# A graph network on one Trainium2 core: six slots and earlier gathers in layer 0, the comparisons moved there, deeper rings in the node-row stage

**Profile.** One profiled execution on the slowest core, in us unless ns is written; L12 is line 12 of the kernel. 1 busy time (PEld: TensorE's weight loads), 2 busy tenths in 40 slices (PEclk: granted clock), 3 DMA queues, 4 the chain that ended last, 5 costly groups with the idle time before them and its releaser, 6 DMA issues. The chain is left out here.

```text
span 2243.3 us, 36842 instructions
## 1 busy us (share of the span) xinstructions
PE 1743.7 (78%) x9170; PEld 1442.8 (64%) x9170; DVE 1523.9 (68%) x4925; ACT 1038.7 (46%) x2746; POOL 1248.9 (56%) x1333
## 2 busy tenths in 40 slices
PE   2748788778555596998889655539999999999994
PEld 1326666667433475777667554537888888888884
DVE  2966767666478555775567666658788887777773
ACT  0004444444256732669046555535455555555552
POOL 0016777666467677667576354447776555445412
PEclk9978889898855699999999888869999999999997
DMA  2945666656554376875689556656676766777753
GB/s 65 326 159 175 199 200 203 195 189 198 151 120 107 94 201 131 97 86 155 200 93 95 68 178 185 192 167 215 215 230 227 229 223 182 177 195 188 188 182 98
DMA packets 203864, 380.14 MB, mean 169 GB/s; under 512 B 54892, under 2 KB 138910, under 8 KB 202570
## 3 DMA queue, kind: packets, MB, share of 16 engines
q0 software_dynamic: 65600, 127.71, 28.6%
q1 hardware_dynamic: 135786, 199.92, 28.3%
q10 hardware_dynamic: 2368, 51.20, 7.1%
HBM read 237.76 MB, written 196.67 MB: 194 GB/s over the span
## 5 line engine op out<-in xcount | busy, mean ns | idle before, releaser
L1494 PE MATMUL banks<-upd,wt 128*128 128x256 f32 x1568 | 373.1, 381 | 0.0
L1494 PEld LDWEIGHTS banks<-upd,wt 128*128 128x128 f32 x1568 | 300.0, 191 | 44.0 <-issue 0.3
L1421 POOL DMA_INDIRECT out<-big,first_dst x100 | 159.8, 1598 | 225.2 <-issue 129.3
L996 POOL DMA_INDIRECT own_rows<-projected,pidx x200 | 189.0, 945 | 106.9 <-PE banks L1070 45.0
L904 POOL DMA_INDIRECT meta<-node_table,gidx x200 | 198.2, 991 | 70.3 <-issue 60.6
L1433 ACT ACTIVATE h_m<-h_m,nmr_m,rstd_m 128x256 f32<-128x256 f32 x392 | 202.5, 593 | 0.4 <-DVE nmr_m L1575 0.4
L1580 DVE TENSOR_TENSOR xs<-banks,xs 128x512 f32<-128x512 f32 x196 | 134.5, 686 | 98.5 <-PE banks L1494 98.5
L1018 ACT ACTIVATE big<-summed_l 128x256 f32 (+1 forms) x200 | 81.5, 409 | 242.2 <-DVE summed_l L1115 242.2
L1061 PE MATMUL banks<-big,wt 128*128 (+1 forms) x800 | 191.1, 381 | 0.0
L1049 PE MATMUL banks<-wt,big 128*128 128x256 f32 x800 | 180.2, 385 | 12.9 <-DVE own_rows L1101 12.9
L720 PE MATMUL banks<-wt,hT 128*128 128x256 f32 x800 | 186.2, 386 | 0.0
(11 more groups left out here) (260 smaller groups left out, 4083.1 us busy)
## 6 DMA issues: line engine op xcount, KB each, us to landing
xs<-out SPq DMA_DIRECT2D x98, 512.0 KB
out<-xs SPq DMA_DIRECT2D x98, 512.0 KB, 3.3
out<-in_x ACTq DMA_DIRECT2D x50, 520.0 KB
projected<-own_rows SPq DMA_DIRECT2D x100, 256.0 KB, 3.9
out<-in_x ACTq DMA_DIRECT2D x24, 1000.0 KB
rows_f<-sorted_edges SPq DMA_DIRECT2D x50, 256.0 KB
summed_l<-dst_row SPq DMA_DIRECT2D x50, 256.0 KB
xrow<-sorted_edges SPq DMA_DIRECT2D x50, 256.0 KB, 3.6
```

What stands on the lines that cost most here:

```text
L996: g.indirect_dma_start(out=rows[:, 2 * q + u, :], out_offset=None, in_=m.projected, in_offset=bass.IndirectOffsetOnAxis(ap=m.pidx[:, 2 * c ...
L1421: g.indirect_dma_start(out=m.out, out_offset=bass.IndirectOffsetOnAxis(ap=m.first_dst[:, t:t + 1], axis=0), in_=rows[:, t, :], in_offset=N ...
L1494: last = pe.matmul(ps[:, 2 + b, n * D:n * D + D], hT[:, c % 2, 2 * b + n, kh * P:kh * P + P], m.upd[:, kh, :], start=False, stop=True, ski ...
```

**Starting point.**

| what | before |
|---|---|
| time, median of 3 | 2250.31 us (2248.34 to 2251.4) |
| profiled execution, its own time | 2244.99 us |
| its span in the trace | 2243.3 us |
| TensorE (PE) busy | 1743.7 us, 78% |
| VectorE (DVE) busy | 1523.9 us, 68% |
| ScalarE (ACT) busy | 1038.7 us, 46% |
| GpSimd (POOL) busy | 1248.9 us, 56% |
| mean rate of the DMA engines | 169 GB/s |
| adds of messages to the output (L1421), 100 | 1.598 us each |

**Task.**

```python
h = jnp.maximum(_layernorm(x, axis=-1), 0.0)
x = x + _L0_gnn_ref(h, src, dst, thetas, phis, gammas, betas)
h = jnp.maximum(_layernorm(x, axis=-1), 0.0)
x = x + _L1_gnn_ref(h, edge_index, edge_type_500, relation_emb, msg_w, msg_b, upd_w, upd_b, gate_w, gate_b)

# _L0_gnn_ref, three layers
xi = x[src]; xj = x[dst]
e = jax.nn.relu((xj - xi) @ thetas[l].T + xi @ phis[l].T)
agg = jax.ops.segment_max(e, src, num_segments=N)
agg = jnp.where(agg < -1e+30, 0.0, agg)
x = jax.nn.relu((agg - mu) * jax.lax.rsqrt(var + BN_EPS) * gammas[l] + betas[l])

# _L1_gnn_ref
m = clifford_linear(h_src * r_uv, msg_w, msg_b) * gate * norm
h_agg = jax.ops.segment_sum(m, dst, num_segments=num_nodes)
h_out = clifford_linear(h_hc + h_agg, upd_w, upd_b)
```

**Patch.** Layer 0 gets six slots of two tiles in place of four, the last two in the space of `m.same`, which is not in use yet, and GpSimd issues a chunk's gathers five chunks ahead of the scatter in place of three. The 100 comparisons of `first_in_group` leave layers 1 and 2, with their loads of keys; VectorE does them in layer 0 now, two tiles to a chunk, on 512 destinations loaded every second chunk. In the node-row stage the ring of loaded rows has eight places in place of four, in the space of `m.same`, the loads go out five chunks ahead in place of three, and TensorE fills three pairs of PSUM banks in turn in place of two. In the last stage `need` holds a count for every tile in place of one for every group of four, so GpSimd reads it and waits before each add. The declarations and waits of `first_in_group` in `layers` that fall away are not shown in full.

```diff
@@ -181,7 +181,7 @@
         m.gates = sb("gates", [P, TILES], F32)
         m.sums = sb("sums", [P, 2, 2, CHUNKS], F32)
         m.coef = sb("coef", [P, 3, 2], F32)
-        m.need = sb("need", [1, GROUPS], I32)
+        m.need = sb("need", [1, TILES], I32)
         m.first_dst = sb("first_dst", [P, TILES], I32)
         m.scale = sb("scale", [P, TILES], F32)
         m.src_info = m.meta[:, :, 0:4].bitcast(I32)
@@ -243,8 +243,8 @@
     dve_own, pool_own = sem("dve_own0"), sem("pool_own0")
     top_ready, top_ps, dst_out = sem("top_ready"), sem("top_ps"), sem("dst_out")
     top = m.big[0:TILES, 9500:9501]
-    tops = m.big[0:1, 9600:9600 + 4 * GROUPS].rearrange("p (w g) -> p w g", w=4)
-    topi = m.big[0:1, 9800:9800 + GROUPS].bitcast(I32)
+    tops = m.big[0:1, 9600:9600 + 4 * TILES].rearrange("p (w t) -> p w t", w=4)
+    topi = m.big[0:1, 10100:10100 + TILES].bitcast(I32)
     NEG = {(0, 3), (1, 2), (2, 3)}
     BLOCK = [[0, 1, 2, 3], [1, 0, 3, 2], [2, 3, 0, 1], [3, 2, 1, 0]]
 
@@ -508,10 +508,11 @@
 def rank_and_layer0(nc, m):
 
     sb, sem, ps = m.sb, m.sem, m.psum
-    SLOTS = 4
+    SLOTS = 6
     TS = 2 * SLOTS
-    row = [sb(f"row{j}", [P, SW], F32) for j in range(TS)]
-    xd = [sb(f"xd{j}", [P, D], F32) for j in range(TS)]
+    room = m.same[:, :].bitcast(F32)
+    row = [sb(f"row{j}", [P, SW], F32) if j < 8 else room[:, (j - 8) * SW:(j - 7) * SW] for j in range(TS)]
+    xd = [sb(f"xd{j}", [P, D], F32) if j < 8 else room[:, 4 * SW + (j - 8) * D:4 * SW + (j - 7) * D] for j in range(TS)]
     gi = [sb(f"gi{j}", [P, 2], I32) for j in range(TS)]
     place = [sb(f"place{j}", [P, 1], I32) for j in range(TS)]
     stats = sb("stats", [P, 4, 6], F32)
@@ -526,6 +527,12 @@
 
     junk = m.meta[:, :, :].rearrange("p t w -> p (t w)")[:, 0:3 * CW].bitcast(BF16).rearrange("p (n k) -> p n k", n=6)
     keys = sb("keys_of_chunk", [P, 2, CW], I32)
+    ends = sb("ends_r", [P, SLOTS // 2, GW], F32)
+    junk_e = sb("junk_e", [P, (GT + 1) * GT // 2 * P], BF16)
+    first_to = sb("first_to", [P, GW], BF16)
+    before = sb("before_r", [P, TILES], F32)
+    ends_in = [sem(f"ends_in{q}") for q in range(SLOTS // 2)]
+    compared = Signal(sem("compared"), 5)
     occ = sb("occ", [P, 2], F32)
     looked = sb("looked", [P, 2], F32)
     rankf = sb("rankf", [P, 2], F32)
@@ -546,7 +553,14 @@
                 sp.dma_start(keys[:, q % 2, :], bass.AP(tensor=m.keys.tensor, offset=c * CW, ap=[[0, P], [1, CW]]))\
                   .then_inc(keys_in[q], 16)
 
-            staged(sp, CHUNKS, SLOTS, (0, load_keys))
+            def load_ends(c, q, turn):
+
+                if q % 2 == 0:
+                    sp.wait_ge(compared.sem, compared.free(c, 5))
+                    sp.dma_start(ends[:, q // 2, :], bass.AP(tensor=m.dst_row.tensor, offset=c * CW, ap=[[0, P], [1, GW]]))\
+                      .then_inc(ends_in[q // 2], 16)
+
+            staged(sp, CHUNKS, SLOTS, (0, load_keys), (0, load_ends))
 
         @block.gpsimd
         def _(g):
@@ -572,7 +586,7 @@
                     g.indirect_dma_start(out=m.sorted, out_offset=bass.IndirectOffsetOnAxis(ap=place[j][:, 0:1], axis=0),
                                          in_=row[j][:, :], in_offset=None).then_inc(scattered[q], 16)
 
-            staged(g, CHUNKS, SLOTS, (0, scatter), (3, gather))
+            staged(g, CHUNKS, SLOTS, (0, scatter), (5, gather))
             for q in range(SLOTS):
                 g.wait_ge(scattered[q], len(range(q, CHUNKS, SLOTS)) * 32)
 
@@ -580,6 +594,9 @@
         def _(v):
             chain = Chain(v, dve_own)
             v.sem_inc(occ_done.sem, occ_done.ahead)
+            v.sem_inc(compared.sem, compared.ahead)
+            v.memset(first_to[:, 0:GW - P], 1.0)
+            chain(v.tensor_copy(first_to[:, GW - P:GW], m.earlier[:, 0, 0:P]))
             v.tensor_copy(run[:, :, :, :], m.base[:, :, :, :]).then_inc(run_ready, 1)
 
             def statistics(c, q, turn):
@@ -637,8 +654,23 @@
                 for u in range(2):
                     v.tensor_scalar(row[2 * q + u][:, C_E:C_E + D], ps[:, 2, u * D:u * D + D], 0.0, None, ALU.max).then_inc(row_ready, 1)
 
-            staged(v, CHUNKS, SLOTS, (0, finish), (1, count_equal), (2, statistics), (2, scales), (1, place_edges),
-                   chain=chain, counts=(0, 0, 1, 1, 0))
+            def first_in_group(c, q, turn):
+
+                v.wait_ge(ends_in[q // 2], (turn + 1) * 16)
+                v.wait_ge(compared.sem, compared.free(c, 2))
+                settle(v, m)
+                for u in (2 * (q % 2), 2 * (q % 2) + 1):
+                    t = c * 2 + u % 2
+                    to = u * (u + 1) // 2 * P
+                    last = v.scalar_tensor_tensor(junk_e[:, to:to + u * P + P], ends[:, q // 2, 0:u * P + P], m.numbers[:, bass.ds(t, 1), 1],
+                                                  first_to[:, GW - P - u * P:GW], ALU.is_equal, ALU.mult, accum_out=before[:, bass.ds(t, 1)])
+                last.then_inc(compared.sem, 1)
+
+            staged(v, CHUNKS, SLOTS, (0, finish), (1, count_equal), (2, statistics), (2, scales), (1, place_edges), (0, first_in_group),
+                   chain=chain, counts=(0, 0, 1, 1, 0, 0))
+            v.wait_ge(compared.sem, compared.done(CHUNKS - 1))
+            chain(v.tensor_scalar(before[:, :], before[:, :], 0.0, float(2 * N), ALU.is_gt, ALU.mult))
+            chain(v.tensor_tensor(m.first_dst[:, :], before[:, :], m.numbers[:, :, 1], ALU.add))
 
         @block.scalar
         def _(a):
@@ -964,15 +990,7 @@
                     sp.dma_start(m.projected[bass.ds(c * CW, CW), :].rearrange("(u p) k -> p u k", p=P),
                                  own[:, q, :, :]).then_inc(stored[n][q], 16)
 
-                def load_keys(c, q, turn):
-
-                    if q % 2 == 0:
-                        ahead_of = (q + 2 * n) % GT
-                        sp.wait_ge(compared[n].sem, compared[n].free(c, 3))
-                        sp.dma_start(keys[:, q // 2, :], bass.AP(tensor=m.dst_row.tensor, offset=c * P + (n * CHUNKS - ahead_of) * P,
-                                                                 ap=[[0, P], [1, GW]])).then_inc(keys_in[n][q // 2], 16)
-
-                staged(sp, CHUNKS, SLOTS, (2, load_keys), (0, store))
+                staged(sp, CHUNKS, SLOTS, (0, store))
 
         @block.gpsimd
         def _(g):
@@ -1115,22 +1128,7 @@
                     v.tensor_tensor(summed[:, q % 2, :, :], ps[:, SLOTS + q, :].rearrange("p (h e) -> p h e", h=2), maxima[:, q % 2, :, :],
                                     ALU.add).then_inc(sum_ready[n].sem, 1)
 
-                def first_in_group(c, q, turn):
-
-                    k, u = q // 2, (q + 2 * n) % GT
-                    to = u * (u + 1) // 2 * P
-                    v.wait_ge(keys_in[n][k], (turn + 1) * 16)
-                    v.wait_ge(compared[n].sem, compared[n].free(c, 3))
-                    settle(v, m)
-                    v.scalar_tensor_tensor(junk_k[:, to:to + u * P + P], keys[:, k, 0:u * P + P], m.numbers[:, bass.ds(c + n * CHUNKS, 1), 1],
-                                           first_to[:, GW - P - u * P:GW], ALU.is_equal, ALU.mult,
-                                           accum_out=before[:, bass.ds(c + n * CHUNKS, 1)]).then_inc(compared[n].sem, 1)
-
-                staged(v, CHUNKS, SLOTS, (0, first_in_group), (0, copy_rows))
-                v.wait_ge(compared[n].sem, compared[n].done(CHUNKS - 1))
-                if n == L - 2:
-                    chain(v.tensor_scalar(before[:, :], before[:, :], 0.0, float(2 * N), ALU.is_gt, ALU.mult))
-                    v.tensor_tensor(m.first_dst[:, :], before[:, :], m.numbers[:, :, 1], ALU.add)
+                staged(v, CHUNKS, SLOTS, (0, copy_rows))
                 chain(v.memset(maxima[:, 1, :, :], 0.0))
                 staged(v, CHUNKS, SLOTS, (0, scan), (0, add_own))
                 v.wait_ge(squared[n].sem, squared[n].done(CHUNKS - 1))
@@ -1148,7 +1146,9 @@
     sem = lambda n: m.sem(f"{n}_x")
     LD = 4
     XS = 4
-    xrow = sb("xrow", [P, LD, 2, D], F32)
+    XL = 8
+    PS = 3
+    xrow = m.same[:, :].bitcast(F32)[:, 0:XL * 2 * D].rearrange("p (q u k) -> p q u k", q=XL, u=2)
     x2 = sb("x2", [P, XS, 2, D], F32)
     base = sb("base_x", [P, LD, 2, D], F32)
     hrow = sb("hrow", [P, LD, 2, D], F32)
@@ -1173,17 +1173,17 @@
         @block.sync
         def _(sp):
             def load(c):
-                if c >= LD:
-                    sp.wait_ge(x2_ready, c - LD + 1)
-                sp.dma_start(xrow[:, c % LD, :, :], m.sorted[c * CW:c * CW + CW, C_X:C_X + D].rearrange("(u p) w -> p u w", p=P))\
-                  .then_inc(loaded[c % LD], 16)
+                if c >= XL:
+                    sp.wait_ge(x2_ready, c - XL + 1)
+                sp.dma_start(xrow[:, c % XL, :, :], m.sorted[c * CW:c * CW + CW, C_X:C_X + D].rearrange("(u p) w -> p u w", p=P))\
+                  .then_inc(loaded[c % XL], 16)
 
             def store(c):
                 sp.wait_ge(h_ready, c + 1)
```

(31 more changed lines are left out.)

**Effect.** The kernel after the change took 2189.8 us (median of 4, 2187.35 to 2190.79), against 2250.86 us before on the same chip (median of 4).

A forecast was written before the change was run, and what follows sets the result against it. The prediction took GpSimd's issues to bound layer 0, GpSimd's look-ups layers 1 and 2, and the ScalarE, TensorE and VectorE loop the node rows. 12 + 13 + 23 + 3 = 51 us, so 2250 - 51 = 2199 us, range 2178 to 2222.

The forecast's parts named there:

- 12 us in layer 0: Layer 0: gathering further ahead takes back only GpSimd's waits around the scatters, part being pipeline fill and tail; 12 us gained.
- 13 us in layers 1 and 2: Layers 1 and 2: with the comparisons gone, 13 us gained, since VectorE is not the limit there.
- 23 us in the node-row stage: Node-row stage: removing VectorE's 48.1 us of waits for the load exposes TensorE, so only 23 us is gained.
- 3 us at the end: Last stage: waiting tile by tile lets about two adds go earlier; 3 us gained, less the extra register loads.
- 1.25 us: Node-row stage: time the ring saves at each late load, between TensorE's products ending and the load letting VectorE start.
- 18 such occasions: Node-row stage: 48.1 us in waits of about 2.6 us, taken as 18 times the saving recurs.
- The third pair of PSUM banks: Node-row stage: a third bank does not shorten the loop through ScalarE's two steps, TensorE and VectorE.
- the bound of 24 us: Layers 1 and 2: at most 24 us gained, as the gathers waited 24.1 us for the stores.
- GpSimd's pace: Layer 0: GpSimd's gathers and scatters, about 1 us each with 0.3 us between, set the pace; its issue work stays.
- the comparisons fit into VectorE's waits: Layer 0: two comparisons a chunk, 0.55 us each plus a 0.08 us read, fit into VectorE's 2.3 us wait.
- The strongest counter-case of the prediction: Layer 0: comparisons lengthen VectorE's turn beyond GpSimd's; 1.2 us a chunk costs 60 us, ending near 2260 us; slower 0.04.

**Why the prediction was right, and where its terms were off.**

The prediction called the change faster, 2199 us with a range of 2178 to 2222 us; 2189.8 us was measured. It summed four terms: 12 us in layer 0, 13 us in layers 1 and 2, 23 us in the node-row stage, 3 us at the end. The traces show 4.3, 20.2, 28.4 and 4.7 us. The sum came out better than its terms: layer 0 gave 8 us less than counted, the other three 14 us more.

**The main cause is the load of the node rows, which came too late.** With only the ring of eight places and loads five chunks ahead put into the kernel before, the time fell from 2238.39 to 2211.3 us, and the node-row stage took 191.4 us, as with the whole change (192.2 us). The second part, of nearly the same size, is the pair of six slots and moved comparisons (of each tile's destinations with those of its group): together they took the kernel down by 25.5 us, 17 to 19 us of it in layers 1 and 2, which the comparisons left, and 5 to 8 us in layer 0. The count for each tile gave 5.0 us. The three add up to 57.6 us, of the 61.1 us that the whole change gave on its own chip.

**The node-row stage: the load was the cause, but about half of the gain came by a way that the prediction does not have.** The prediction said that removing the wait for the load only exposes TensorE, which is ready 1.25 us earlier, and made 18 such occasions out of 48.1 us of waiting: 23 us. VectorE's additions stand in pairs, before and after. From the fifth addition to the 49th, 22 pairs, a pair took 8.03 us on average before and 6.74 us after, and 22 times the difference is 28.3 us, the whole gain of the stage. But the 1.25 us was read at a moment when TensorE ran at its upper clock. At most pairs of the kernel before it did not:

```profile
1371.45 1.92 PE L1253 MATMUL banks<-ident,big 128*128 128x128 f32 x8
...
1373.61 0.69 DVE L1289 TENSOR_TENSOR x<-banks,xrow 128x512 f32<-128x512 f32 x1 [2.68 <-DMA xrow<-sorted_edges]
```

The eight products took 1.92 us at a granted clock of 0.50, in place of 1.05 us at 1.00, and ended 0.24 us before the addition: here the load hid little. The products took 1.7 to 1.9 us at 17 of 23 pairs before, and at 16 of these the addition began 0.03 to 0.81 us behind them; only at the six pairs with fast products was it 1.29 to 1.58 us. With the loads early the gap is 0.04 us. Beyond that, the gaps of the 23 pairs add up to 14 us. That is my estimate of what the early loads alone could bring at the clock of before; the sum's 23 us counted each wait as if it were one beside fast products. The other half came, by the same estimate, with the clock. After, 19 of the 23 pairs had fast products:

```profile
1322.74 1.91 PE L1253 MATMUL banks<-ident,big 128*128 128x128 f32 x8
...
1324.70 0.69 DVE L1289 TENSOR_TENSOR x<-banks,same 128x512 f32<-128x512 f32 x1 [2.83 <-PE banks L1253]
...
1331.27 0.69 DVE L1289 TENSOR_TENSOR x<-banks,same 128x512 f32<-128x512 f32 x1 [1.34 <-PE banks L1253]
...
1333.89 0.69 DVE L1289 TENSOR_TENSOR x<-banks,same 128x512 f32<-128x512 f32 x1
...
1337.84 0.69 DVE L1289 TENSOR_TENSOR x<-banks,same 128x512 f32<-128x512 f32 x1 [1.34 <-PE banks L1253]
```

A pair with fast products takes 6.57 us (1331.27 to 1337.84). The one with slow products took 8.06 us (from an addition at 1316.64 to that at 1324.70), as long as a pair of the kernel before, with no load waited for. So that the term came near the measured gain is in part luck. The clock's rise goes with the ring: the mean granted clock of the stage was 0.90 with the ring, alone or in the whole change, and 0.78 to 0.81 in all six kernels without it. What sets it was not tried. A load of 256 KB took 3.6 us from issue to landing in the kernel before and 3.5 us after: the ring did not make it faster, it only started it earlier.

**The third pair of PSUM banks, said to shorten nothing, shortened nothing**: alone it left the kernel at 2238.08 us against 2238.39 us, because TensorE waits there for ScalarE's features (79.7 us before), not for free banks.

**Layers 1 and 2: the bound of 24 us held, the share of it too small.** The prediction gave at most 24 us, GpSimd's two waits for the stores, and counted 13 us, about TensorE's 12.9 us behind VectorE. What starts the gathers, though, is the last store, and that follows VectorE's last copy. Before, VectorE's last copy of layer 2 began at 1119.6 us, 4.4 us after TensorE's last product had begun, since it worked through comparisons in order; after, the two begin 0.4 us apart (1095.5 and 1095.1 us). GpSimd's wait for the stores fell from 20.3 to 9.5 us in layer 2, and from 3.7 us to nothing in layer 1, where the look-ups now set the end. These, which the prediction took to stay, also spread over 98.6 us in place of 101.5 us. Up to the first gather, layer 1 took 6.3 us less, and from there to that of layer 2 another 13.3 us. With only the comparisons moved, these layers took 490.3 us, against 506 to 508 us in the kernels beside it: the move of the comparisons is the cause.

**Layer 0: GpSimd's pace was right, that the comparisons fit into VectorE's waits was wrong, and with it the term.** The prediction let VectorE's 2.3 us of waiting a chunk swallow 1.3 us of comparisons. Moved alone, with four slots of loaded rows, they lengthened layer 0 to 495.8 us from 462 to 466 us and made the kernel 8.5 us slower: GpSimd waited 62.3 us for VectorE's rows while VectorE waited 108.3 us for GpSimd's gathers. So VectorE waited because GpSimd had been let go late by VectorE itself, and work added there delays the next gathers. The strongest counter-case of the prediction, that they lengthen VectorE's turn, named the right danger, and its 1.2 us a chunk came to 0.6 to 0.7 us. With six slots the gathers run two chunks further ahead and the loop hardly binds: with slots and comparisons GpSimd waited 9.9 us for rows, and layer 0 took 458.0 us. The slots alone are worth 13 to 17 us (449.5 us), as the waits said, and the comparisons then still cost 8.5 us: GpSimd's issues summed to 303.3 us in place of 294.9 us. That is the missing part of the 12 us, of which the whole change gave 4.3.

**The end: two adds earlier, as counted.** Before, eight adds ran after the last stores, from 2216.25 to 2234.48 us in two groups of four; after, six, from 2162.58 us:

```profile
2162.58 1.55 POOL L1421 DMA_INDIRECT out<-big,first_dst  x1 [25.93 <-SPq L1395]
2164.44 1.55 POOL L1421 DMA_INDIRECT out<-big,first_dst  x1 [0.31 <-issue]
2169.73 1.55 POOL L1421 DMA_INDIRECT out<-big,first_dst  x1 [3.74 <-issue]
...
2175.30 1.55 POOL L1421 DMA_INDIRECT out<-big,first_dst  x1 [0.30 <-issue]
```

Two adds with the gaps before them are 3.7 us (2 x 1.86); the reads of the count add nothing that these gaps show. The prediction counted 3 us. The stage fell by 4.7 us, and by the change of the count alone the kernel fell by 5.0 us.

**What to carry to other kernels.**

Idle time of an engine that works in order is room for new work only if nobody waits for what it does next; here VectorE idled 117 us in layer 0, and 49 us of added work still lengthened the stage by 30 to 33 us, until the gathers ran far enough ahead to open the loop. Two changes that share a loop must be priced together: the slots alone gave 18.6 us, the comparisons alone cost 8.5 us, together they gave 25.5 us. When a late transfer hides a second chain nearly as long, look at many periods and not at one, and at the granted clock in each: the 1.25 us read at one addition held at 6 of 23 pairs, and about half of the gain goes by the estimate to TensorE's running at its upper clock more often.

**What the runs showed of the hardware.**

TensorE's granted clock can cost a stage in which TensorE is far from always busy. In the node-row stage TensorE was busy half of the time, and the clock of 0.50 or 1.00 under eight products (1.92 or 1.05 us) made a pair of chunks take 8.06 or 6.57 us.

An indirect DMA's issue on GpSimd can grow with what VectorE does beside it. With the comparisons in layer 0 its 300 issues took 298.8 us (comparisons moved alone), 301.0 us (whole change) and 303.3 us (slots and comparisons), without them 293.0 to 294.9 us. The timeline of the kernel after shows one such issue beside a comparison:

```profile
390.52 0.95 POOL L579 DMA_INDIRECT same<-in_x,gi  x1 [0.30 <-issue]
...
391.77 1.18 POOL L579 DMA_INDIRECT same<-in_x,gi  x1 [0.30 <-issue]
...
392.05 0.75 DVE L665 SCALAR_TENSOR_TENSOR junk_e<-ends_r,numbers,first_to 128x512 bf16<-128x512 f32 x1
```

The issue that has the 512-wide comparison beside it took 1.18 us, the one before it 0.95 us. It is not alone: of the gathers of layer 0 in this kernel, the 14 that overlap a 512-wide comparison by more than 0.3 us took 1.16 us on average, the 29 that overlap one of 128 or 256 took 0.95 to 0.96 us, and the 107 beside neither these nor the comparisons of sources (L624) 0.98 us. Scatters grow too, beside the older comparisons of sources: 39 of them took 1.10 us, and 57 beside no comparison 0.99 us. So part of the growth is that issues now fall beside other work of VectorE. The Trainium skill describes an exclusive lock on a pair of SBUF ports that VectorE and GpSimd share ("SBUF — State Buffer", section "Who interferes with whom"); it counts copies, casts and tensor_scalar among the operations that can take it, and says that one with two SBUF inputs contends only with a GpSimd instruction that reads. The comparison is none of the first three and has two SBUF inputs. The durations above show that issues grow beside the widest form and not beside the narrow ones; whether a port is the reason was not tried.

The kernel before took 12 us less on the second chip than on the first. Kernels that leave layers 1 and 2 as they were took some 10 us less there, at the same instructions. What differs was not tried; gains are compared within one chip only.
